# Projecting six query heads of slot 1, and two each of slots 2 and 3, one slot later

### What is the reference?

```python
q = (x @ wq).reshape(b, t, 16, 128); k = (x @ wk).reshape(b, t, 4, 128); v = (x @ wv).reshape(b, t, 4, 128)
q = _rms_norm(_apply_rope(q, cos, sin)); k = _rms_norm(_apply_rope(k, cos, sin))
scores = einsum('bqhd,bkhd->bhqk', q, repeat(k)) * scale
probs = softmax(where(causal, scores, MASK_VAL))
y = einsum('bhqk,bkhd->bqhd', probs, repeat(v)).reshape(b, t, 2048)
x = x + y @ wo                      # x inside the attention is layernorm(x)
x = x + (silu(h @ wg.T) * (h @ wu.T)) @ wd.T      # h = layernorm(x)
```

### What was edited?

In slot 0's window the query units of group 1 are made beside those of group 0 only for heads 0 to 9. For heads 10 to 15 only group 0's unit is made there (two heads form a pair), and group 1's six units stand at the front of the next window, from the same weight pieces. The windows of slots 1 and 2 end at head 13, so heads 14 and 15 of groups 2 and 3 are projected among the first units of the next window. The next window opens for the filler 12 steps before slot 0 ends. A head's first scores now call for filler up to the last unit of its pair, whichever that is.

```diff
+LATE = 2
+LATE0 = 6
@@ make_units
+        late = []
         for h in range(NH):
             w = piece("q", h)
             self.q_unit[0, h] = unit("Q", 0, h, 0, w)
+            if h < NH - LATE0:
+                self.q_unit[1, h] = unit("Q", 1, h, 0, w)
+                self.q_pair[0, h] = self.q_pair[1, h] = pair("Q01", 0, h)
+            else:
+                late.append((h, w))
+                if h % 2:
+                    self.q_pair[0, h - 1] = self.q_pair[0, h] = pair("Q", 0, h - 1)
+        self.window_end = [len(self.units)]
+        for h, w in late:
             self.q_unit[1, h] = unit("Q", 1, h, 0, w)
-            self.q_pair[0, h] = self.q_pair[1, h] = pair("Q01", 0, h)
-        self.window_end = [len(self.units)]
+            if h % 2:
+                self.q_pair[1, h - 1] = self.q_pair[1, h] = pair("Q", 1, h - 1)
         for j in (1, 2):
...
                 if h % 2:
                     self.q_pair[j + 1, h - 1] = self.q_pair[j + 1, h] = pair("Q", j + 1, h - 1)
-            self.window_end.append(len(self.units))
+                if h == NH - LATE - 1:
+                    self.window_end.append(len(self.units))
...
+        self.pair_last = {}
+        for key, p in self.q_pair.items():
+            self.pair_last[p] = max(self.pair_last.get(p, 0), self.q_unit[key])
@@ scores
-            while self.pos <= self.q_unit[st.j, st.h | 1 if st.j > 1 else st.h] or \
-                    (st.j == 0 and self.pos <= self.q_unit[1, st.h]):
+            while self.pos <= self.pair_last[p]:
                 self.fill(8, True)
             self.force_pair(p)
@@ run
-            if self.steps[max(n - 1, 0)].j != window:
-                window = self.steps[max(n - 1, 0)].j
+            now = self.steps[max(n - 1, 0)].j
+            if now == 0 and n >= ends[0] - 3 * LEAD - 3:
+                now = 1
+            if now != window:
+                window = now
                 self.limit = self.window_end[window]
             stop = ends[window]
```

### What does the profiler show before the change?

The page is one execution under the profiler, slowest core; times in us unless marked ns, Lnnn a source line. Parts: engine busy times, 40 slices in busy tenths (PEclk is TensorE's granted clock), DMA queues, the critical chain, the costliest instruction groups (busy, mean ns, idle before and its releaser), DMA issues.

```text
span 3741.7 us, 56095 instructions; the slowest of 8 cores (3724.7 to 3741.7 us)
## 1 busy us (share of the span) xinstructions
PE 3632.8 (97%) x18039; PEld 1630.7 (44%) x18396; DVE 2238.7 (60%) x3002; ACT 1351.7 (36%) x1812; POOL 1185.9 (32%) x1222
## 2 busy tenths in 40 slices
PE   7899999999999999999999999999999999999999
PEld 3444344444443344444444444444444444444444
DVE  4677556453523637756755765866665665664664
ACT  3356456656688823213212212212211221221221
POOL 3133013111210013343343344344334334334334
PEclk9999999999999999999999999999999999999999
DMA  9135853651351176666566566579567557557557
GB/s 159 35 57 105 201 110 74 172 116 23 78 104 46 55 199 122 124 150 121 102 152 119 102 147 124 102 161 226 86 115 154 85 109 158 88 96 167 91 85 186
DMA packets 167256, 440.02 MB, mean 118 GB/s; under 512 B 15040, under 2 KB 35648, under 8 KB 166720
## 3 DMA queue, kind: packets, MB, share of 16 engines
q0 software_dynamic: 96032, 297.83, 46.3%
q1 hardware_dynamic: 70944, 138.57, 10.8%
HBM read 637.67 MB, written 71.30 MB: 189 GB/s over the span
## 4 chain that ended last, share of the span: by engine, by line
PE 88%; DVE 3%; issue 3%; DMA 2%; ACT 2%; POOL 1%; DVEq 0%; ACTq 0%; POOLq 0%; SPq 0%
PE ps L1891 60%; PE ps L1332 14%; PE ps L1379 5%; PE ps L1343 5%; PE ps L1392 2%; DMA xa<-xg 1%; ACT probs L1430 1%; DMA scr_o<-op 1%; PE ps L1361 0%; DMA raw<-wg 0%; POOL t1a L1738 0%; PE ps L1292 0%; DVE yc L1529 0%; PE ps L1419 0%; DMA op<-xo 0%
## 5 line engine op out<-in xcount | busy, mean ns | idle before, releaser
L1430 ACT ACTIVATE probs<-ps 128x1024 bf16<-128x1024 f32 (+1 forms) x576 | 542.9, 949 | 297.0 <-PE ps L1343 288.2
L1976 ACT ACTIVATE m<-ps 128x512 f32<-128x512 f32 x192 | 114.6, 597 | 1098.0 <-PE ps L1891 1098.0
L1891 PE MATMUL ps<-xa,scomb 128*128 128x512 bf16 x2011 | 481.0, 379 | 1.9
L1891 PE MATMUL ps<-xa,raw 128*128 128x512 bf16 x2001 | 479.4, 380 | 2.9 <-issue 0.6
L1891 PE MATMUL ps<-gt,raw 128*128 128x512 bf16 x2009 | 464.9, 381 | 7.8 <-DVE fr L2112 3.1
L1891 PE MATMUL ps<-xt,raw 128*128 128x512 bf16 x2010 | 461.5, 379 | 4.5 <-DVE gt L2084 2.5
L1853 POOL TENSOR_TENSOR m<-m,m 128x512 f32<-128x512 f32 x192 | 275.4, 1435 | 524.2 <-ACT m L1987 524.2
L1891 PE MATMUL ps<-gt,scomb 128*128 128x512 bf16 x1503 | 349.0, 379 | 1.8
L1379 PE MATMUL ps<-probs,vT 128*128 128x512 bf16 (+7 forms) x1249 | 317.2, 342 | 21.7 <-DVE yc L1529 14.1
L1343 PE MATMUL ps<-qy,kT 128*128 128x512 bf16 (+7 forms) x1235 | 314.9, 342 | 11.6 <-ACT probs L1430 6.6
L1891 PEld LDWEIGHTS ps<-gt,raw 128*128 128x128 bf16 x2048 | 201.0, 98 | 250.7 <-issue 11.7
(11 more groups left out here) (193 smaller groups left out, 4326.1 us busy)
## 6 DMA issues: line engine op xcount, KB each, us to landing
raw<-wg POOLq DMA_DIRECT2D x128, 512.0 KB, 7.5
raw<-wu POOLq DMA_DIRECT2D x128, 512.0 KB, 7.3
raw<-wd POOLq DMA_DIRECT2D x128, 512.0 KB, 8.6
fs<-scr_o SPq DMA_DIRECT2D x64, 512.0 KB, 11.4
ring<-wq POOLq DMA_DIRECT2D x48, 512.0 KB, 6.3
ring<-scr_wo POOLq DMA_DIRECT2D x48, 512.0 KB, 5.4
scr_o<-fs SPq DMA_DIRECT2D x48, 512.0 KB, 10.9
op<-xo SPq DMA_DIRECT2D x64, 256.0 KB, 7.3
```

Of the source, the lines that this page charges most:

```text
L1430: e.activation(probs[st.n % NPROB][:, 0:st.ncol], ps[:, (k % 2) * 1024:(k % 2) * 1024 + st.ncol], AF.Exp, scale=SCALE).then_inc(a_ex, 1)
L1891: mm = e.matmul(bank(x), weights(k, m, i), moving(kind, m, i), start=m in (1, 2, 3) and i == 0, stop=i == 7, skip_group_check=m > 3)
L1976: e.activation(m3[:, :], bank(x), AF.Copy).then_inc(a_sn, 1)
```

### How fast was the old version?

| | before |
|---|---|
| time, median of 3 runs | 3742.82 us (3740.54 to 3749.38) |
| span of the profiled execution, slowest core (core 2) | 3741.7 us |
| spans of the 8 cores | 3724.7 to 3741.7 us |
| PE busy | 3632.8 us (97%) |
| DVE busy | 2238.7 us (60%) |
| ACT busy | 1351.7 us (36%) |
| POOL busy | 1185.9 us (32%) |
| share of PE in the chain that ended last | 88% |

### Did it help?

The edit cost 0.8% of the run time.

The changed kernel takes 3772.98 us, median, against 3741.68 us of the kernel before on the same chip: ratio 1.008, 95% interval [1.0063, 1.0097]. It is 31 us slower. The page after has a span of 3772.0 us on the slowest core (core 3), and the work is the same: ACT 1354.1 us busy against 1351.7, POOL 1180.6 against 1185.9, DVE 2221.5 against 2238.7. PE shows 3666.0 us against 3632.8, but the records of before lack some matmuls (2011 of 2048 in one group), so busy PE of the two isn't compared.

The account below looks back on a forecast made before the run. The prediction took TensorE to bound the kernel, with only its idle time and clock able to change. Its terms, -5 - 1 + 4 - 1 = -3 us, led from 3742.8 to about 3739 us, range 3725 to 3750.

Parts of the forecast that it names:

- the lead of three heads is eaten: Slot 0's first 36 steps: filler falls from 10.7 to 8 matmuls a step while heads up to 9 cost 32 each.
- 4 us, at heads 9 and 10: Slot 0: heads 9 and 10 start one or two steps of about 2.7 us behind their projection; 4 us new stalls.
- a chain of 8.5 us: A pair's rotations, add and square, 4.7 us, then sums, logarithm, exponential and product: estimated 8.5 us in all.
- the way to the other side: Pair chains at heads 9, 10, 12, 14 open 5.5 us each, 18 us more than counted: 3757 us; slower, chance 0.09.
- the thin end of slot 0: Slot 0's last heads, 337 to 370 us, idle 6.0 us; the moved units were to give 5 us back.
- the turn to slot 2: Turn from slot 1 to 2, 750 to 760 us, idles 2.2 us; two late heads may give 1 us back.
- TensorE's idle time from 200 to 337 us: Three rope pairs fewer on VectorE there were to be worth perhaps 1 us of the 7.3 us idle.
- the fall of the clock from 404 to 450 us: Granted clock 0.85 at 404 to 450 us costs 6.9 us; left as is, about 3727 us if kept up without open chains.

### Why was the prediction wrong?

The prediction was 3739 us, within 0.3% of before, with a range of 3725 to 3750 us; the kernel took 3773 us, 0.8% more than before.

**What it was, in one sentence.** The change spreads slot 0's query projections, which TensorE does between the steps of the attention, over the same 36 steps with 288 in place of 384 matmuls (8 a step for 10.7), while heads 0 to 9 still cost 32 each; the projection's lead over the attention is used up, the chain from a pair's sums to its product stands open at heads 7, 8, 9, 10 and 12, TensorE waits 20.3 us there, and its clock falls. With the old pace put back and every unit still moved, the kernel took 3735.1 us (0.998 of before); with the slow pace alone in the kernel before, and nothing moved, it took 3843.2 us (1.027; four runs of 3827 to 3858 us).

**Seen rightly: the mechanism.** The prediction said that the lead of three heads is eaten, with 8 matmuls dealt out a step where each head to 9 needs 32 in its three steps, and which chain would stand open. The trace shows that chain: sums 0.61, logarithm 1.12, exponential 1.07, product 1.24 us, and the scores 0.14 us behind.

**The step that failed: how many heads, and so the size of the stalls.** It counted 4 us, at heads 9 and 10. Measured are six waits of 20.3 us in all, five of them of 3.6 to 4.4 us: 8.1 us at heads 9 and 10, and 12.0 us at heads 7, 8 and 12, which it had put at nothing. The 4 us do not follow from its own figures either: a chain of 8.5 us against one or two steps of 2.7 us leaves 3.1 to 5.8 us open at each of the two heads. And the 8.5 us were the bare chain. An item list that all engines follow in order delays a chain's parts further than their durations say. At head 7, 36 unit matmuls behind its last unit, the product stands two items ahead of the scores. The squares were done at 267.8 us, but the sums came at 269.8 us, behind eight unit matmuls; the exponential was done at 272.8 us, but the product came at 276.8 us, behind a mask that itself had to wait and three rotations. So this head waited 4.4 us with a lead that looked long enough.

**The step that was missing: the clock.** The prediction counted the clock only where it was low already, and did not say that it would fall behind the new stalls; the way to the other side had no price for it either. In the changed kernel the granted clock is 0.93 from 200 to 300 us and 0.85 from 300 to 350 us, against 1.00 before: between the two levels, 2.4 and 1.2 GHz, part of these stretches ran at the lower one, behind waits of about 4 us. Eight matmuls behind such a wait took 3.41 us, against 1.89 us at the full clock. With 16 useless matmuls in each of the five waits the clock stayed at 0.98 to 1.00 and the kernel took 3761.6 us, 11 us less. The Trainium skill's page "TensorE: Matmul & The Clock Gate", Part 1, says that the clock gate follows how busy the engine has been and halves its rate when it idles. This trace agrees: the rate fell behind the idle time, and filling that time alone kept it up.

**The other missing step: a load that hung on the moved units.** The first residual tiles are loaded into buffers once the last query unit of group 1 is rotated. The change moved that unit behind the opening of the next window, to just ahead of the output projections. The load was issued at 393.5 us, took 17.2 us to land beside the next group's x, and TensorE stood for 6.6 us. With that load alone hung on group 0's last unit the kernel took 3764.2 us, 7 to 9 us less. The moved units alone do not make this wait: with the old pace put back and the load still hung on them, it was issued at 350.3 us and nothing waited for it. The prediction went through the order of units and not through the conditions of the loads that name a unit.

**The gains were small.** It expected 5 us from the thin end of slot 0, where in the kernel before four waits for the copy of the output bank, 5.2 us in all, stood from 337 to 370 us; at the end of slot 0 two waits of 0.3 us are left. Over all four slots these waits fell by 1.7 us only (17.2 to 15.5 us), as others came in elsewhere. It allowed 1 us for the turn to slot 2; the kernel in which only heads 14 and 15 of groups 2 and 3 are moved took 3740.0 us beside 3744.2 us (0.9991, interval up to 1.0002), a gain that can't be told from none. And it took 7.3 us for TensorE's idle time from 200 to 337 us in the kernel before, of which some 2 us are 11 matmuls that the trace has no record of (704 matmuls, 715 weight loads). Its terms add up to 3739.8 us, which it gave as 3739.

**Why the old pace beats the kernel before by some 7 us is open.** All units moved and the old pace put back gave 3735.1 us beside 3742.5 us. The prediction left the fall of the clock from 404 to 450 us as it was. With the old pace it is gone, but so it is with heads 14 and 15 of groups 2 and 3 alone moved, whose gain is not clear of noise. It is worth at most 3.2 us on most cores (46 x 0.07) and 6.9 us on the slowest one. What gives the rest was not isolated.

**The strongest way to the other side, a slower kernel, came true in kind.** It was worded as chains standing open at four heads (9, 10, 12 and 14) and priced at 3757 us, outside the range already. The chains stood open at five, heads 7, 8, 9, 10 and 12, and these waits alone were near its 22 us; the clock (10 to 11 us) and the load (7 to 9 us) carried the time on to 3773 us.

### What carries over to other kernels?

When work that feeds a consumer is dealt out over fixed steps, taking items out of the deal also slows the items that stay, if the quota is what is left divided by the steps left: compute the lead of producer over consumer item by item, before and after, and compare it with the chain between them, and with what stands ahead of each part of the chain in its engine's list. In this kernel a wait of TensorE of some microseconds cost about one and a half times its length, as the clock fell behind it: 20.3 us of waits, another 10 to 11 us of clock. With the slow pace put into the kernel before, 59 us of new waits came with a loss of 86 to 101 us. And when a unit moves, look for every load, semaphore value and buffer whose condition names that unit.

### What was not expected of the hardware?

80 matmuls of no use, put into five waits of about 4 us, made the kernel 11 us faster (3761.6 us against 3773.0 us), with the clock at 1.00 in place of 0.85 from 300 to 350 us. And moderate waits in a row hold the clock low for long: with the slow pace put into the kernel before, and so a wait at nearly every head, the granted clock was 0.80 to 0.87 over 200 us and 0.84 to 0.90 over the next 100, by core.
